# A graph-network kernel: weight loads issued later, the first slot in four transfers, x loaded through ScalarE's queue

### What does this kernel compute?

```
def _layer(h, M, W_in, b_in, W_out, b_out, W_self, b_self, gamma, beta):
    A = M / (jnp.sum(M, axis=0, keepdims=True) + EPS)
    mask = A > THRESH
    W = jnp.where(mask, A, 0.0)
    T = h @ W_in + b_in
    weighted_sum = jnp.einsum('ji,jd->id', W, T)
    weight_sum = jnp.sum(W, axis=0)
    has_edge = jnp.any(mask, axis=0)
    agg = jnp.where(has_edge[:, None], weighted_sum / (weight_sum[:, None] + EPS), T)
    agg = agg @ W_out + b_out
    out = agg + (h @ W_self + b_self)
    return layernorm(out) * gamma + beta

h = relu(_layer(x, adj, ...256 wide...))
h = relu(_layer(h, adj, ...128 wide...))
x = layernorm(x + h)
```

### What was edited?

The four blocks of slot 0 are four transfers with semaphores of their own, and TensorE waits block by block. All eight pieces of `x` go through ScalarE's queue as its first work. ScalarE issues the weights after it has counted slot 1; GpSimd issues its constants once TensorE has finished slot 2. The transposes of the weights move from after slot 3 to after slot 6, their products from after slot 5 to after slot 7, VectorE's copies of the products from after slot 7 to after slot 0 of panel 1; TensorE's wait for them moves from `stage_layer1` to `stage_own`.

```diff
+        def first_blocks(sp, src):
+            for b in range(BLK):
+                sp.dma_start(slot_view(0)[:, b, :], src[b * P:(b + 1) * P, 0:PANEL]) \
+                    .then_inc(block_in[b] if b < BLK - 1 else loaded[0], 16)
+
+        def first_blocks_in(eng):
+            for b in range(BLK - 1):
+                eng.wait_ge(block_in[b], 16)
...
-                    if isinstance(p, int) and p == 0:
-                        if load_x:
-                            sp.dma_start(xs[:, BLK * q:BLK * q + BLK, :], rows_of[:, BLK * q:BLK * q + BLK, :]) \
-                                .then_inc(x_in[q], 16)
-                    else:
+                    if not (isinstance(p, int) and p == 0):
...
-                    sp.dma_start(slot_view(q), column_panel(src, p, q)).then_inc(S.loaded[q], 16)
+                    if load_x and isinstance(p, int) and p == 0 and q == 0:
+                        first_blocks(sp, src)
+                    else:
+                        sp.dma_start(slot_view(q), column_panel(src, p, q)).then_inc(S.loaded[q], 16)
...
             def stage_own(r, par):
                 pe.wait_ge(S.edge_ready, r + 1)
+                if isinstance(r, int) and r == 0:
+                    pe.wait_ge(setup_done, 1)
...
-                if isinstance(r, int) and r == 0:
-                    pe.wait_ge(setup_done, 1)
-                else:
+                if not (isinstance(r, int) and r == 0):
                     pe.wait_ge(S.v_done, r)
...
-                    pe.wait_ge(S.loaded[q], (p + 1) * 16)
+                    by_block = wait_x and not post and q == 0
+                    if not by_block:
+                        pe.wait_ge(S.loaded[q], (p + 1) * 16)
...
+                        if by_block:
+                            pe.wait_ge(block_in[b] if b < BLK - 1 else loaded[0], 16)
...
-                    if wait_x and not post and q == 3:
+                    if wait_x and not post and q == 6:
                         pe_setup(pe)
-                    if wait_x and not post and q == 5:
+                    if wait_x and not post and q == 7:
                         pe_setup_products(pe)
...
                     count_slot(p, q)
-                    if not post and detect and q == 3:
+                    if not post and detect and q == 1:
+                        act_weights(act)
+                    if not post and detect and q == 6:
                         act_setup(act)
...
                     slot(p, q)
-                    if not post and detect and q == 2:
+                    if not post and detect and q == 6:
                         dve_setup(dve)
-                    if not post and detect and q == 7:
+                    if detect and isinstance(p, int) and p == 1 and q == 0:
                         dve_setup_products(dve)
...
+            pool.wait_ge(S1.slot_pe, 3)
             for dst, src in ((wA[:, 1, :], W_self1), (wB[:, :, D:2 * D], W_self2.rearrange("(c k) n -> k c n", c=2)),
...
         @block.scalar
         def _(act):
-            (the nine transfers of weights and bias columns, now in act_weights)
+            for q in range(SLOTS):
+                act.dma_start(xs[:, BLK * q:BLK * q + BLK, :], rows_of[:, BLK * q:BLK * q + BLK, :]) \
+                    .then_inc(x_in[q], 16)
             act.wait_ge(const_ready, 3)
             act_pass1(act, S1, True)
```

More of the change, by code:

```diff
@@ L267, in gnn_program @@
         x_in = [sem(f"x_in{q}") for q in range(SLOTS)]
+        block_in = [sem(f"block_in{b}") for b in range(BLK - 1)]
         const_ready = sem("const_ready")
@@ L472, in pe_setup_products, with act_weights @@
             pe.matmul(ps[:, T[1], 2 * D:3 * D], st_b[:, 2, :], st_out2, start=True, stop=True).then_inc(setup_m, 1)
+        def act_weights(act):
+            with nc.allow_non_contiguous_dma("columns of the small bias vectors"):
+                act.dma_start(bincol[:, 0:2], b_in1.rearrange("(c k) -> k c", c=2)).then_inc(bias_in, 16)
+                act.dma_start(bincol[:, 2:3], b_in2.rearrange("(c k) -> k c", c=1)).then_inc(bias_in, 16)
+            act.dma_start(st_in1, W_in1).then_inc(weights_in, 16)
+            act.dma_start(st_out1, W_out1.rearrange("(c k) n -> k c n", c=2)).then_inc(weights_in, 16)
+            act.dma_start(st_in2, W_in2.rearrange("(c k) n -> k c n", c=2)).then_inc(weights_in, 16)
+            act.dma_start(st_out2, W_out2).then_inc(weights_in, 16)
+            act.dma_start(st_w1, W1.rearrange("l o i -> o l i")).then_inc(weights_in, 16)
+            act.dma_start(st_w2, W2.rearrange("l o i -> o l i")).then_inc(weights_in, 16)
+            act.dma_start(st_wm, Wm).then_inc(weights_in, 16)
         def act_setup(act):
@@ L623, in count_slot @@
                 act.wait_ge(S.loaded[q], (p + 1) * 16)
+                if detect and isinstance(p, int) and p == 0 and q == 0:
+                    first_blocks_in(act)
                 col = p * SLOTS + q
@@ L786, in slot @@
                 dve.wait_ge(S.loaded[q], (p + 1) * 16)
+                if detect and isinstance(p, int) and p == 0 and q == 1:
+                    dve.wait_ge(S.loaded[0], 16)
+                    first_blocks_in(dve)
                 if detect and q in DVE_ZERO_SLOTS:
```

### What did one profiled run look like?

One profiled execution on the slowest core, in us unless ns is written; L12 is line 12 of the kernel. 1 busy time (PEld: TensorE's weight loads), 2 busy tenths in 40 slices (PEclk: granted clock), 3 DMA queues, 4 the chain that ended last, 5 costly groups with the idle time before them and its releaser, 6 DMA issues.

```text
span 1005.7 us, 11506 instructions
## 1 busy us (share of the span) xinstructions
PE 936.3 (93%) x3516; PEld 639.1 (64%) x3516; DVE 745.3 (74%) x969; ACT 570.4 (57%) x630; POOL 293.8 (29%) x359
## 2 busy tenths in 40 slices
PE   3999999999995888899999689999999999999995
PEld 1555565565563665566666367787878787878783
DVE  0798988988987563577777579777777787777760
ACT  3898798797794453466666353434343434344442
POOL 4025325325323230456666660010101010101011
PEclk9999999999997898999999889999999999999998
DMA  8998676767710384899998999999797979797800
GB/s 236 368 383 281 219 228 224 233 226 226 230 66 3 126 280 146 301 312 366 360 359 269 217 207 216 213 224 192 155 194 153 193 156 191 155 198 150 164 1 22
DMA packets 235226, 212.21 MB, mean 211 GB/s; under 512 B 8032, under 2 KB 173536, under 8 KB 235184
## 3 DMA queue, kind: packets, MB, share of 16 engines
q1 hardware_dynamic: 224000, 205.55, 76.8%
q10 hardware_dynamic: 10640, 5.31, 2.0%
q0 software_dynamic: 544, 0.86, 0.6%
HBM read 207.49 MB, written 4.19 MB: 210 GB/s over the span
## 4 chain that ended last, share of the span: by engine, by line
PE 71%; DVE 9%; POOL 9%; issue 4%; ACT 4%; DMA 3%; DVEq 0%; SPq 0%; ACTq 0%; POOLq 0%
PE ps L571 20%; PE ps L1197 11%; PE ps L1191 11%; PE ps L1192 11%; PE ps L1221 4%; DVE ml L1092 3%; PE ps L552 3%; DMA ring<-in_adj_dram 3%; PE ps L1144 2%; PE ps L1228 1%; PE ps L1135 1%; POOL ln L658 1%; DVE bnst L698 1%; PE ps L538 1%; PE ps L537 1%
## 5 line engine op out<-in xcount | busy, mean ns | idle before, releaser
L571 PE MATMUL ps<-ring,xs 128*128 128x512 f32 x512 | 229.4, 602 | 16.9 <-DMA ring<-in_adj_dram 16.9
L1288 ACT ACTIVATE mh<-ring 128x2048 fp32r<-128x2048 f32 x64 | 122.5, 1914 | 200.3 <-PE ps L1197 195.4
L1373 DVE TENSOR_TENSOR ml<-ring,mh 128x2048 fp32r<-128x2048 f32 x64 | 148.4, 2318 | 87.0 <-ACT mh L1288 87.0
L571 PEld LDWEIGHTS ps<-ring,xs 128*128 128x128 f32 x512 | 97.5, 193 | 128.7 <-issue 110.3
L1092 DVE TENSOR_TENSOR ml<-ring,mh 128x1024 fp32r<-128x1024 f32 x96 | 121.3, 1310 | 53.9 <-ACT mh L968 52.8
L1366 DVE STREAM_TRANSPOSE ring<-ring 128x2048 f32<-128x2048 f32 x64 | 147.6, 2307 | 13.2 <-DMA ring<-in_adj_dram 6.5
L655 POOL TENSOR_TENSOR ln<-mv,lnc 128x4 f32<-128x4 f32 x32 | 31.2, 975 | 365.4 <-DVE mv L702 365.4
L628 ACT ACTIVATE junk_a<-ring,nbig 128x2048 int8<-128x2048 f32 x64 | 128.0, 2000 | 12.0 <-DMA ring<-in_adj_dram 7.6
L968 ACT ACTIVATE mh<-ring 128x1024 fp32r<-128x1024 f32 x96 | 98.3, 1055 | 35.2 <-PE ps L1135 27.8
L1191 PE MATMUL ps<-mh,x1h 128*128 128x512 f32 x256 | 111.5, 435 | 6.6 <-DVE x1l L1271 6.6
L798 DVE TENSOR_TENSOR acc<-acc,ring 128x2048 f32<-128x2048 f32 x48 | 111.4, 2322 | 4.5 <-DMA ring<-in_adj_dram 3.7
(11 more groups left out here) (161 smaller groups left out, 1370.7 us busy)
## 6 DMA issues: line engine op xcount, KB each, us to landing
ring<-in_adj_dram SPq DMA_DIRECT2D x120, 1024.0 KB, 6.4
ring<-in_adj_dram SPq DMA_DIRECT2D x256, 256.0 KB, 5.2
xp<-in_x_dram SPq DMA_DIRECT2D x16, 256.0 KB, 7.0
xs<-in_x_dram SPq DMA_DIRECT2D x8, 256.0 KB, 10.3
x_rows<-z ACTq DMA_DIRECT2D x8, 256.0 KB, 6.1
self<-in_L_gnn_x_dram SPq DMA_DIRECT2D x16, 128.0 KB, 3.9
ring<-x_rows SPq DMA_DIRECT2D x8, 256.0 KB, 6.3
xp<-x_rows SPq DMA_DIRECT2D x8, 256.0 KB, 6.1
```

What stands on the lines that cost most here:

```text
L571: last = pe.matmul(ps[:, par, :], xs[:, k, :], ring[:, q, b * PANEL:(b + 1) * PANEL], start=(k == 0), stop=False, skip_group_check=True)
L1288: act.activation(pieces(mh, q), turned_slot(q), ACT.Copy).then_inc(hi3, 1)
L1373: dve.tensor_tensor(pieces(ml, q), turned_slot(q), pieces(mh, q).bitcast(FP32), ALU.subtract).then_inc(lo3, 1)
```

### How fast was the old version?

| what | before |
|---|---|
| median of 3 runs | 1006.8 us |
| the profiled execution's own time | 1007.51 us |
| span of its trace | 1005.7 us |
| TensorE matmul busy | 936.3 us (93%) |
| VectorE, ScalarE, GpSimd busy | 745.3, 570.4, 293.8 us |
| chain that ended last: TensorE, VectorE, DMA | 71%, 9%, 3% |
| TensorE idle ahead of `xs` matmuls, for a slot of `adj` | 16.9 us, in 2 waits |

### What was expected?

TensorE was taken as bound by transfers at the start, later by its own work. Slot 5 at 34.5 us plus 14 us put panel 1 at 48.5 us, 4.4 us earlier, giving 1002.4 us, range 997.0 to 1006.2 us.

### Did it help?

Run time went up by 0.85%.

The changed kernel takes 1015.67 us (median of four runs, 1014.78 to 1016.76), the kernel before 1006.25 us (four runs, 1005.66 to 1007.36). The medians differ by 9.4 us; the ratio is 1.0085 with a 95% interval of 1.0073 to 1.0098, which is some 8.6 us. The profiled executions took 1014.78 and 1007.51 us, with spans of 1013.0 and 1005.7 us, so the two traces differ by 7.3 us.

The account below looks back on a forecast made before the run.

Parts of the forecast that it names:

- TensorE is bound by transfers at the start, the first block lands near 4.5 us and slot 1 near 13 us: Start of pass 1: without the weights and constants, first block near 4.5 us, slot 1 near 13 us, 4.2 MB with x.
- Some 4.8 us go to a slow clock after the first two waits of the kernel before: Slots 0 to 3 before the change: about 4.8 us more in matmuls, put down to a slow clock after two waits.
- What moves at the start reaches the end: Whatever the start moves should reach the kernel's end, since pass 1 is TensorE's own chain.
- Slot 5 lands near 34.5 us: Panel 0: 8.7 MB at 370 GB/s, 2 us to begin and nine tenths of 10.1 us; before, 38.91 us.
- nine tenths of the late loads: Share of the 10.1 us of DMA time for weights and constants counted before slot 5 lands.
- From slot 5 to panel 1 TensorE needs 14 us: End of panel 0: slots 5 to 7, transposes (1.3 us) and products (2.4 us) take 14 us; panel 1 starts at 48.5 us.
- its rival: Weights issued at 18 us land late, TensorE stands at the transposes beyond 50 us; about 1010 us, slower 0.09.
- The way to the slower side: Late weights hold TensorE at the transposes beyond 50 us, constants delay stage_own; about 1010 us, chance of slower 0.09.
- The gain of 4.4 us without that trouble: Panel 1 starts at 48.5 us instead of 52.9 us, 4.4 us earlier, with no wait for weights counted.

### Why was the prediction wrong?

The forecast was 1002.4 us, 4.4 us faster; the kernel took 1015.67 us, 9.4 us more than before by the medians. The main cause is that x and then the weights go through ScalarE's queue, one behind the other. ScalarE stands 13.45 us to issue x, comes to the weights at 19.89 us, needs until 34.20 us to issue them, the last lands at 49.56 us, and TensorE waits 6.78 us for it in front of the transposes. With x put back on SyncE's queue and the rest of the change kept, the kernel took 1007.06 us, a ratio to the kernel before of 0.9993 (0.9979 to 1.0006) instead of 1.0085. With x left where it was and only the weights moved to SyncE's queue, the kernel took 1010.24 us, a ratio of 1.0022 (1.0012 to 1.0033).

Point by point:

- **TensorE is bound by transfers at the start, the first block lands near 4.5 us and slot 1 near 13 us.** Near, and partly by luck: the first matmul ran at 5.51 us, 1 us later (the last thing to land for it was x), and slot 1 began at 12.41 us. The sum had all of x (2.1 MB) in by then; by 12.4 us ScalarE's queue had moved 0.97 MB.
- **Some 4.8 us go to a slow clock after the first two waits of the kernel before.** Shown for 2.8 us of it: in slots 1 to 3 the granted clock was 0.50 from 22 to 27 us. For the 2.0 us of slot 0 it isn't, since the column has 1.00 from 10 to 16 us although the first matmuls were as long.
- **What moves at the start reaches the end.** Right, in the other direction. Panel 1 began 6.54 us later (59.45 against 52.91 us), the same piece of 40 matmuls began 6.54 us later in both traces (78.86 against 72.32 us), and the span grew by 7.3 us.
- **Slot 5 lands near 34.5 us.** Near: it began at 33.33 us. That was partly luck, for the sum had nine tenths of the late loads done by then. The constants were, but ScalarE's queue had moved 2.13 MB by 33.3 us, which is x and hardly anything of the weights' 1.12 MB; the last weight came at 49.56 us.
- **From slot 5 to panel 1 TensorE needs 14 us.** This is the step that failed; it took 26.1 us. By the timeline and the chain: slot 5 5.40 us, a wait of 0.49, slot 6 3.70, the wait for the last weight 6.78, the transposes 2.80 instead of 1.3, slot 7 4.56 instead of 3.44, the products 2.4. The forecast put the wait for weights at nothing. Yet by its own sum TensorE comes to the transposes at 41.4 us (34.5 and two slots of 3.44), and weights issued from 18 us that need 25 us, as it says in its rival, land at 43 us or later. The last weight's own way from issue to landing was no longer than before (16.44 against 19.3 us); what grew was the time to issue the nine, 14.3 against 5.9 us, and it began only at 19.89 us. Of the 12.1 us of excess 7.3 are waits and 4.8 longer matmuls. The latter go with the clock: these are the windows of 30 to 60 us of the changed kernel (start and end, length, busy us of the engines, then granted clock, DMA share and GB/s):

```profile
30.00:40.00 10.00, 6.18 (x10) 2.50 (x11) 3.10 (x2) 5.60 (x5) 0.00 (x0) 0.83 0.90 282
40.00:50.00 10.00, 3.22 (x9) 1.29 (x8) 9.11 (x12) 9.72 (x11) 0.00 (x0) 0.89 1.07 371
50.00:60.00 10.00, 10.00 (x36) 6.82 (x35) 0.52 (x2) 8.21 (x12) 0.00 (x0) 0.77 1.06 378
```

  In the kernel before the granted clock was 1.00 in all three. TensorE stood 4.37 us ahead of slot 5, and was busy for 3.22 us of the second window; after these pauses a part of its work ran at 1.2 GHz instead of 2.4 GHz (the granted clock was 0.50 from 49.6 to 52.3 us, with a transpose recorded at 0.42 us, where the kernel before has 0.27 us).
- **ScalarE had no term in the sum.** The prediction has it only as the owner of a queue. Its busy time did not change (570.4 and 570.5 us), but the time in which it issues transfers isn't counted in that. Two runs show that this time costs as well. When the transfers stayed and TensorE used the weights later (in panel 1), its wait for weights disappeared, the kernel took 1017.28 us and the ratio stayed at 1.0084: the products waited 4.10 us for ScalarE's copies, and VectorE waited 12.95 us for the products. When the weights were issued ahead of all counts, the wait for them fell to 1.72 us, the one for ScalarE's copies became 12.39 us, and the kernel took 1023.27 us.
- **The way to the slower side was named, and too small.** The prediction had TensorE standing at the transposes until beyond 50 us, with 1010 us and a chance of 0.09. That is what happened: TensorE stood there until 49.69 us, and the kernel took 1015.67 us. The constants, which that passage had delaying a later stage, have no wait in the trace. What the passage leaves out is that the weights stand behind x in one queue, where in the kernel before they had a queue without x, and that ScalarE stands while it issues them.
- **The gain of 4.4 us without that trouble was too large too.** With x on SyncE's queue (1007.06 us) nothing waited for weights, and panel 1 began only 1.0 us earlier than before the change. TensorE reached slot 4 early and stood 6.88 us there, and 2.65 us at slot 5, which began at 37.45 us: the loads came in just then, and the rate fell to 130 GB/s between 28.5 and 30 us. When the loads were put back to the head as well, the kernel took 1009.57 us, so late loads were worth 2.5 us there and are not by themselves the cause of the loss.

Why x took so long although it was issued first is seen in the packets: from 10 to 20 us SyncE's queue had 1685 packets with 2.70 MB, ScalarE's 1690 packets with 0.84 MB. How the loss divides between the late landing of the weights and the time in which ScalarE stands to issue them stays open: each hides the other. ScalarE's 13 us for x alone did not show as a loss once the weights had left its queue for SyncE's: it had caught up by 29.9 us. (Slot 4 came at 35.3 us there instead of 25.3 us, so it had more time to.) With GpSimd as issuer of x both were gone (1011.05 us, ratio 1.0025, 1.0009 to 1.0041), and what was left was waits for slots and a slower clock behind them.

### What carries over to other kernels?

Before transfers are put on an engine's queue, ask what that engine has to do next and what stands behind them in that queue; the busy time of the engine in the profile doesn't show either. A transfer issued first is not one that arrives first: with another queue busy x got its share by packets here, so its 0.5 KB rows moved slowly beside the larger ones of `adj`. And where the DMA engines are busy from the beginning, as here, moving loads later moved the wait; the gain was only what the loads' new place could hide.

### What did the runs show of the hardware?

- Issuing a 256 KB transfer with 512-byte rows from ScalarE took 0.46 us while little was outstanding, and 2.6 to 3.5 us for each of the last three of eight. The nine weight loads behind x took ScalarE 14.3 us; with x on SyncE's or GpSimd's queue they took 4.6 and 4.5 us, though in the latter run one issue of SyncE's lasted from 11.30 to 19.90 us, over most of them. So it is not the other engine's issuing that holds ScalarE; the reading that fits is that an issue has to wait while much is outstanding in its own queue, but how much, no run shows. SyncE's issues of 1 MB were as uneven in the changed kernel: 0.69 us for slot 4, 7.04 us for slot 5. The Trainium skill, "DMA: Bandwidth & Descriptors", section "Issuing engines are not separate DMA queues", says that issuing from several engines at once only saves the sequencer the time to start the transfers, which it calls usually small beside the transfer itself; here the eight issues took 13.45 us, and the transfers landed 4.7 to 21.0 us after theirs.
- In the windows in which two queues had work throughout, they got nearly equal numbers of packets, not of bytes. In the kernel before it was 879 packets on SyncE's queue and 870 on ScalarE's from 10 to 20 us, with 1.14 and 0.48 MB; in the changed kernel 1685 and 1690. Between GpSimd's queue and SyncE's, with x on GpSimd, it was 366 and 371 from 10 to 16 us, with 1.20 and 0.73 MB.
- The same x issued by GpSimd went in larger packets: with x there, the window of 10 to 20 us has 454 packets of GpSimd's queue with 1.46 MB, 3.2 KB each (1.46 MB / 454), and 955 packets of SyncE's with 1.89 MB, since x was nearly done after 16 us. The eight issues took 6.15 us.
